# First attention in half blocks, with normalisation on GpSimd and the softmax's division moved to the result's rows

### What is the reference?

```python
x = x + _layernorm(_L0_attn_ref(_layernorm(x, axis=-1), wq, bq, wk, bk, wv, bv, wo, bo), axis=-1)
...
def _L0_attn_ref(x, wq, bq, wk, bk, wv, bv, wo, bo):
    scale = jnp.asarray(K_DIM ** 0.5, x.dtype)
    Q = x @ wq + bq
    K = x @ wk + bk
    V = x @ wv + bv
    scores = jnp.einsum('bqk,bsk->bqs', Q, K) / scale
    row = jnp.arange(S)[:, None]
    col = jnp.arange(S)[None, :]
    mask = col <= row + 1
    scores = jnp.where(mask, jnp.asarray(-1000000000.0, scores.dtype), scores)
    attn = jax.nn.softmax(scores, axis=-1)
    out = jnp.einsum('bqs,bsk->bqk', attn, V)
    return out @ wo + bo
```

### Which lines change?

TensorE's program of a block becomes a sequence of half blocks: the scores of the next block's two halves are put between the products of the current one, and the transposition and the projections run two blocks ahead. The probabilities stay undivided; the reciprocal of the row sums multiplies the result's rows, in the operation that adds the bias, now one for each of the four tiles. GpSimd normalises the input of all but the first two blocks, and the result of all but the last two; VectorE does those. The statistics run three blocks ahead. The input comes in three transfers: 4, 4 and 24 tiles.

```diff
--- before.py
+++ after.py
@@ -160,8 +160,8 @@
 
     def pre_statistics(self, dve, n, s):
 
-        if isinstance(n, int) and n < 2 and self.stage.first:
-            dve.wait_ge(self.core.x_loaded, 16 * n + 16)
+        if isinstance(n, int) and n < 3 and self.stage.first:
+            dve.wait_ge(self.core.x_loaded[n], 16)
         for t in range(self.tiles):
             ins = dve.bn_stats(self.pre_st[:, s, t, :], self.tile(n, t))
         ins.then_inc(self.pre_stats_done, 1)
@@ -764,86 +764,106 @@
         xnT, qT, kT = sb("xnT", [128, 2, 512]), sb("qT", [128, 2, 512]), sb("kT", [128, 2, 512])
...
                 def body(n, s, first, last):
-                    pe.wait_ge(q_done, n + 1)
-                    pe.wait_ge(k_done, n + 1)
-                    for b in range(2):
-                        if not first:
-                            pe.wait_ge(pT_done, 2 * n + b - 1)
-                        for h in range(2):
-                            at = b * SEQ + h * 128
-                            ins = pe.matmul(by_half(S[b])[:, h, :], qT[:, s, at:at + 128],
-                                            kT[:, s, b * SEQ:b * SEQ + SEQ], start=True, stop=True)
-                        ins.then_inc(s_full, 1)
+                    prob_transpose(n, 0)
                     if not first:
                         result(n - 1)
-                    pre_transpose(n + 1, 1 - s)
                     if not last:
-                        project(n + 1, 1 - s)
-                    pe.wait_ge(v_done, n + 1)
-                    for b in range(2):
-                        pe.wait_ge(p_done, 2 * n + b + 1)
-                        for k in range(2):
-                            for h in range(2):
-                                ins = pe.transpose(S[b][:, k * SEQ + h * 128:k * SEQ + h * 128 + 128],
-                                                   prob[:, b, h, k * 128:k * 128 + 128], core.ident[:, :])
-                        ins.then_inc(pt_full, 1)
-                    for b in range(2):
-                        pe.wait_ge(pT_done, 2 * n + b + 1)
-                        if b == 0:
-                            wait(pe, oT_done, n)
-                        for k in range(2):
-                            ins = pe.matmul(by_half(O)[:, b, :], v[:, s, 2 * b + k, :], probT[:, b, k, :],
-                                            start=k == 0, stop=k == 1)
-                        ins.then_inc(o_full, 1)
-
-                pre_transpose(0, 0)
+                        pre_transpose(n + 2)
+                        values(n + 1)
+                    outputs(n, 0)
+                    if not last:
+                        scores_of(n + 1, 0)
+                    prob_transpose(n, 1)
+                    if n + 2 < count:
+                        queries_keys(n + 2)
+                    outputs(n, 1)
+                    if not last:
+                        scores_of(n + 1, 1)
+
+                pre_transpose(0)
                 for signal, c in core.loaded(name):
                     pe.wait_ge(signal, c)
-                project(0, 0)
+                queries_keys(0)
+                values(0)
+                pre_transpose(1)
+                for b in range(2):
+                    scores_of(0, b)
+                queries_keys(1)
                 blocks(pe, count, body)
...
                 def body(n, s, first, last):
-                    copy_xnT(n + 1, 1 - s)
-                    exps(n, 0)
-                    exps(n, 1)
+                    copy_probT(n, 0)
                     if not last:
-                        qk(n + 1, 1 - s)
-                    for b in range(2):
-                        eng.wait_ge(pt_full, 2 * n + b + 1)
-                        if not first:
-                            eng.wait_ge(o_full, 2 * n + b - 1)
-                        eng.activation(probT[:, b, :, :], by_half(S[b]), ACT.Copy).then_inc(pT_done, 1)
+                        copy_xnT(n + 2)
+                    copy_probT(n, 1)
+                    if not last:
+                        exps(n + 1, 0)
+                    if n + 2 < count:
+                        qk(n + 2)
                     eng.wait_ge(o_full, 2 * n + 2)
                     wait(eng, y_full, n)
                     eng.activation(oT[:, :, :], by_half(O), ACT.Copy).then_inc(oT_done, 1)
-
-                copy_xnT(0, 0)
+                    if not last:
+                        exps(n + 1, 1)
+
+                copy_xnT(0)
                 for signal, c in core.loaded(name):
                     eng.wait_ge(signal, c)
-                qk(0, 0)
+                qk(0)
+                copy_xnT(1)
+                exps(0, 0)
+                qk(1)
+                exps(0, 1)
                 blocks(eng, count, body)
...
-                def copy_v(n, s):
-                    dve.wait_ge(proj_full, 3 * n + 3)
+                def statistics(n):
+                    wait(dve, norms.xn_done, n - 1)
+                    if n == count:
+                        dve.wait_ge(norms.yn_free, 3)
+                    norms.pre_statistics(dve, n, n % 2)
...
+                    wait(dve, exp_done, 2 * n + b - 1)
...
-                def probabilities(n, b):
-                    dve.wait_ge(exp_done, 2 * n + b + 1)
-                    dve.reciprocal(inv[:, b, :], total[:, b, :]).then_inc(inv_done, 1)
-                    dve.wait_ge(inv_done, 2 * n + b + 1)
-                    for h in range(2):
-                        ins = dve.tensor_scalar(prob[:, b, h, :], prob[:, b, h, :], inv[:, b, h:h + 1], None, ALU.mult)
-                    ins.then_inc(p_done, 1)
-
-                def add_bias(n, s):
+                def invert(n):
+                    dve.wait_ge(exp_done, 2 * n + 2)
+                    dve.reciprocal(inv[:, n % 2, :, :], total[:, n % 2, :, :]).then_inc(inv_done, 1)
+
+                def scale_and_bias(n):
+
+
                     dve.wait_ge(y_full, n + 1)
+                    dve.wait_ge(inv_done, n + 1)
                     wait(dve, norms.yn_done, n)
-                    bias = w["L0a_bo"][:, :].rearrange("p (o f) -> p o f", o=1).to_broadcast([128, tiles, D])
-                    dve.tensor_tensor(y[:, :, :], by_tile(Y), bias, ALU.add).then_inc(y_biased, 1)
+                    for t in range(tiles):
+                        ins = dve.scalar_tensor_tensor(y[:, t, :], by_tile(Y)[:, t, :], inv[:, n % 2, t // 2, t % 2:t % 2 + 1],
+                                                       w["L0a_bo"][:, :], ALU.mult, ALU.add)
+                    ins.then_inc(y_scaled, 1)
+                    norms.post_statistics(dve, n, n % 2, y, y_scaled)
+                    if n >= count - 2:
+                        norms.post_normalise(dve, n, n % 2, y)
 
                 def body(n, s, first, last):
-                    scores_of(n, 0)
-                    scores_of(n, 1)
+                    if n + 3 <= count:
+                        statistics(n + 3)
+                    if not last:
+                        copy_v(n + 1)
+                        scores_of(n + 1, 0)
+                    invert(n)
                     if not first:
-                        add_bias(n - 1, 1 - s)
-                    probabilities(n, 0)
-                    probabilities(n, 1)
-                    if not first:
-                        norms.post_statistics(dve, n - 1, 1 - s, y, y_biased)
+                        scale_and_bias(n - 1)
                     if not last:
-                        copy_v(n + 1, 1 - s)
-                        norms.pre_statistics(dve, n + 2, s)
-                    if not first:
-                        norms.post_normalise(dve, n - 1, 1 - s, y)
-                    if not last:
-                        norms.pre_normalise(dve, n + 2, s, xn_transposed)
+                        scores_of(n + 1, 1)
 
                 for n in range(2):
-                    norms.pre_statistics(dve, n, n)
-                    norms.pre_normalise(dve, n, n, xn_transposed)
+                    statistics(n)
+                    norms.pre_normalise(dve, n, n, None)
+                statistics(2)
                 for signal, c in core.loaded(name):
                     dve.wait_ge(signal, c)
-                copy_v(0, 0)
+                copy_v(0)
+                for b in range(2):
+                    scores_of(0, b)
                 blocks(dve, count, body)
-                add_bias(count - 1, (count - 1) % 2)
-                norms.post_statistics(dve, count - 1, (count - 1) % 2, y, y_biased)
-                norms.post_normalise(dve, count - 1, (count - 1) % 2, y)
+                scale_and_bias(count - 1)
 
             @block.gpsimd
             def _(pool):
                 core.weights.prefetch_converted(pool, name)
 
+                def prepare(n):
+                    norms.pre_rstd(pool, n, n % 2)
+                    if n >= 2:
+                        pool.wait_ge(xn_transposed, n - 1)
+                        norms.pre_normalise(pool, n, n % 2, None)
+
+                def finish(n):
```

(112 more changed lines are left out.)

3 lines of the change are left out of this document (2 added, 1 removed).

### What does the profiler show before the change?

How to read it: one execution, slowest core, us unless ns; L and a number is a source line. 1 busy time by engine, 2 the same in 40 slices (tenths; PEclk the granted TensorE clock), 3 DMA queues, 4 the chain that set the end, 5 groups by cost and what they waited for, 6 DMA issues and landing times. The chain is left out here.

```text
span 2341.1 us, 47787 instructions
## 1 busy us (share of the span) xinstructions
PE 2148.7 (92%) x18388; PEld 1289.1 (55%) x18404; DVE 1384.8 (59%) x3738; ACT 1094.2 (47%) x1779; POOL 705.8 (30%) x1411
## 2 busy tenths in 40 slices
PE   6786999999997999997899969999969999899998
PEld 4533777777775444443566644444436666444443
DVE  6955566666665555543788856777748888212211
ACT  3422455455553444442577753333326777433322
POOL 2233233333332001002567630010135675201000
PEclk9998999999999999999799989999978999999999
DMA  2001000000000000001333300000034333000000
GB/s 64 1 8 52 3 3 3 3 3 3 3 3 16 1 0 1 0 0 57 112 105 99 111 26 0 1 1 1 1 89 110 102 98 94 2 5 9 5 9 9
DMA packets 56035, 70.94 MB, mean 30 GB/s; under 512 B 8258, under 2 KB 43682, under 8 KB 55298
## 3 DMA queue, kind: packets, MB, share of 16 engines
q1 hardware_dynamic: 54978, 66.68, 10.0%
q0 software_dynamic: 832, 1.21, 0.2%
HBM read 52.88 MB, written 14.68 MB: 29 GB/s over the span
## 5 line engine op out<-in xcount | busy, mean ns | idle before, releaser
L1294 DVE TENSOR_REDUCE L3a_neg_max<-L3a_R 128x4 f32<-128x1024 f32 x128 | 154.7, 1220 | 35.6 <-PE L3a_R L1098 35.0
L1294 DVE TENSOR_REDUCE L2a_neg_max<-L2a_R 128x4 f32<-128x1024 f32 x128 | 154.7, 1220 | 34.9 <-PE L2a_R L1098 34.2
L379 PE MATMUL L1f_Y<-L1f_hidden,ffn_weights 128*128 128x512 f32 x320 | 163.1, 599 | 1.1 <-ACT L1f_cwT L599 1.1
L445 ACT ACTIVATE L2f_activated<-L2f_G,zero 128x512 f32<-128x512 f32 (+1 forms) x104 | 71.4, 687 | 188.1 <-PE L2f_C L370 145.0
L503 DVE TENSOR_TENSOR L1f_hidden<-L1f_C,L1f_activated 128x512 f32<-128x512 f32 x128 | 88.5, 691 | 119.3 <-ACT L1f_activated L445 118.3
L445 ACT ACTIVATE L1f_activated<-L1f_G,ffn_weights 128x512 f32<-128x512 f32 x128 | 87.9, 687 | 145.3 <-PE L1f_C L370 144.9
L1185 ACT ACTIVATE L2a_expT<-L2a_R,zero 128x1024 f32<-128x1024 f32 x128 | 139.9, 1111 | 33.9 <-PE L2a_R L1110 33.5
L1185 ACT ACTIVATE L3a_expT<-L3a_R,zero 128x1024 f32<-128x1024 f32 x128 | 139.9, 1111 | 32.0 <-PE L3a_R L1110 31.7
L495 DVE SCALAR_TENSOR_TENSOR L3f_hidden<-L3f_U,ffn_weights,L3f_activated 128x512 f32<-128x512 f32 x32 | 23.8, 746 | 214.6 <-ACT L3f_activated L445 214.4
L363 PE MATMUL L1f_G<-L1f_xnT,ffn_weights 128*128 128x512 f32 x280 | 143.0, 596 | 0.0
L1514 PE MATMUL L1a_G<-L1a_3R_R_and_4z_u,L1a_R_and_u 64*64 64x72 f32 x3072 | 123.1, 226 | 19.0 <-DVE L1a_3R_R_and_4z_u L1759 18.6
(11 more groups left out here) (483 smaller groups left out, 4860.6 us busy)
## 6 DMA issues: line engine op xcount, KB each, us to landing
L2a_q_stack<-L2a_scratch SPq DMA_DIRECT2D x32, 288.0 KB
L2a_k_stack<-L2a_scratch SPq DMA_DIRECT2D x96, 96.0 KB
L3a_q_stack<-L3a_scratch SPq DMA_DIRECT2D x32, 288.0 KB
L3a_k_stack<-L3a_scratch SPq DMA_DIRECT2D x96, 96.0 KB
L2a_scratch<-L2a_parts SPq DMA_DIRECT2D x32, 192.0 KB, 3.5
L3a_scratch<-L3a_parts SPq DMA_DIRECT2D x32, 192.0 KB, 3.6
ffn_weights<-in_L1f_w SPq DMA_DIRECT2D x2, 1024.0 KB, 6.7
ffn_weights<-in_L3f_h SPq DMA_DIRECT2D x2, 1024.0 KB, 7.6
```

Source lines behind the costliest of these rows:

```text
L379: ins = pe.matmul(Y[:, :], w, hid[0:items[k].rows, items[k].buffer, :], start=j == 0, stop=j == len(down) - 1 and not more)
L445: eng.activation(out, gate_bank(s, k)[0:it.rows, :], it.func, bias=core.zero[0:it.rows, :] if it.bias is None else it.bias, scale=1.0 if i ...
L1294: dve.tensor_reduce(nmax[:, n % 2, c // 4, c % 2, at:at + 4], src, AX.X, ALU.max, negate=True)\
```

### How long did it take before?

| | before |
|---|---|
| time, median of 3 runs | 2337.54 us (2337.52 to 2337.68) |
| time of the profiled execution | 2343.11 us |
| span in its profile | 2341.1 us |
| TensorE busy | 2148.7 us (92%) |
| VectorE busy | 1384.8 us (59%) |
| ScalarE busy | 1094.2 us (47%) |
| GpSimd busy | 705.8 us (30%) |
| mean granted TensorE clock | 0.964 |

### Did it help?

The edit hardly moved the run time (-0.45%).

The changed kernel took 2331.23 us (median of 16 runs, 2326.01 to 2334.79), the kernel before 2340.48 us beside it (16 runs, 2336.33 to 2346.98). The ratio is 0.9955, with a 95% interval from 0.9947 to 0.9963: faster by 10.5 us (8.7 to 12.4) by that ratio; the two medians differ by 9.3 us. That lies above the forecast range of 2314 to 2329 us, and the gain is smaller than the forecast 16.4 us. The profiled execution of the changed kernel took 2329.68 us, with a span of 2327.9 us (before 2343.11 and 2341.1) and a mean granted clock of 0.963 (before 0.964).

What follows compares the result with a forecast made beforehand. VectorE was taken to set the first attention's pace, at 12.56 us a block. Seven periods (14.4 us) and the start (about 2 us), with the drain unchanged, gave -16.4 us of 2337.54: 2321 us, range 2314 to 2329.

Steps and rivals of the forecast that it cites:

- the two normalisations taken from VectorE: First attention: input and result normalisations move to GpSimd; with the scaling of the probabilities, 4.7 us a block leave VectorE.
- the forecast's rival: First attention: GpSimd, in program order, delays VectorE and TensorE every block; 13.2 us a block, about 2342 us; slower: chance 0.03.
- seven periods: First attention, block to block: each of seven periods is 2.06 us shorter, 10.5 us instead of 12.56, together 14.4 us.
- start, to the first block's scores: Start of first attention: the second block's tokens, loaded apart, come earlier; first scores worked on about 2 us sooner.
- drain, from the last block's scores: End of first attention: VectorE's faster normalisation stays for the last two blocks, so the drain stays about as it was.
- The pace: First attention's middle: passes from VectorE to TensorE and GpSimd, both near 10.0 us; with 0.5 of waits, 10.5 a block.

### Why was the prediction right on the cause and wrong on the size?

**The cause.** VectorE set the pace of the first attention: it was 95% busy, with 11.9 us of work in a block of 12.56 us. The change takes work and waits from it, so that a block takes 10.27 to 10.67 us, and the stage ends at 114.50 instead of 127.84 us; the rest of the program takes the same in both traces (2213.3 and 2213.4 us). The runs bear out that VectorE's load sets the time until GpSimd's does. The new order alone left VectorE 96% busy and took 11.49 us a block; moving the division alone, in the old order, left it 94% busy at 11.74 us; both together gave 11.27 us at 90%. Once GpSimd normalises as well, GpSimd is 96% busy (29.73 of 31.03 us in three blocks), VectorE 79%, and putting the division back on the probabilities then costs only 0.2 us a block (10.52).

**The parts don't add.** A block is 1.07 us shorter with the new order alone and 0.82 us with the division alone, but 1.29 us with both. Up to the last scores, in one trace each, the order alone is worth 8.8 us and the division alone 8.3 us, but the two together 12.8, order and GpSimd's normalising 12.8, and all three 15.9. At the stage's end the same five are worth 7.7, 8.3, 12.1, 13.6 and 13.3 us: there the third part's 3 us shrink to 1.25 or vanish, since the drain took from 15.25 to 18.57 us in these traces. The timed gains are 6.8 us (4.2 to 9.4) for the order, 3.5 (0.5 to 6.6) for the division and 11.0 (7.7 to 14.3) for both; by themselves they are too coarse to show that the parts overlap.

The forecast counted most of the gain as the two normalisations taken from VectorE (3.3 of 4.7 us a block). That credit was too large: with them put back on VectorE, and the rest of the change kept, a block took 0.93 us more (11.27 against 10.34), the last scores came 3.1 us later, and the time was the same within the interval (0.9953, 0.9939 to 0.9967). Some 0.9 us of the 3.3 was a collision of VectorE's normalisation with GpSimd's addition to x, which the new order alone removes (the same four tiles took 2.05 us and then 1.11); and what else VectorE gains counts only down to the pace that GpSimd then sets. Moved to GpSimd alone, in the old order, the normalisations made the kernel slower: 1.0058 (1.0036 to 1.0079), the stage's end at 142.57 us. That was the forecast's rival, GpSimd's delay passed on through the program order, at work: TensorE waited 3.25 us and ScalarE 6.14 us for a normalised block. The changed kernel runs its statistics three blocks ahead and works in half blocks; which of the two keeps the delay from it, no run separates.

**Where the forecast's sum failed.** Marked by VectorE's work on the scores of each block's second half, the two traces give (the drain runs from the last of these to the stage's end):

| term | forecast, us | trace, us | from |
|---|---|---|---|
| seven periods | -14.4 | -14.7 | 86.96 to 72.25 |
| start, to the first block's scores | -2 | -1.2 | 24.84 to 23.68 |
| drain, from the last block's scores | 0 | +2.5 | 16.04 to 18.57 |
| sum | -16.4 | -13.3 | (rounded from -13.34) |

- The pace was right, and for the reason that the forecast gave for GpSimd: it had 10.5 us a block, from loads of 7.6 us on VectorE and 10.0 on both TensorE and GpSimd; measured were 8.2, 8.9 and 9.9. So GpSimd alone sets the pace, and not TensorE beside it.
- The start was taken for a wait on a transfer, which would end 2 us earlier if the second block's tokens came apart. With them back in the common transfer, the first scores came 0.6 us later, and the stage ended 0.2 us later. What holds the first scores with the change is TensorE: its projections of the first block run until 19.7 us, and the second block's transposition now stands ahead of the scores.
- "The drain stays as it was", put at 0 us, was the term that failed by most: it took 2.5 us more. In the last block TensorE idles 3.28 us for the transposed probabilities; ScalarE copies them only after the second half's exponentials, and those wait for VectorE. The granted clock then stands at 0.50 to the stage's end, and four groups take 7.28 us. With TensorE kept busy in that wait, they took 4.02 us and the drain 16.28 us. The size varies with the execution: after the same wait of 3.28 us the drain took 17.79 us in the kernel with one transfer for the rest of the input and 16.71 us in the one where VectorE normalises, where the clock came back. So the drain cost 0.7 to 2.5 us over the 16.04 us before (where the clock stood at 0.50 from 113.8 to 117.8 us and was back at 1.0 by 119.8), and the profiled execution of the change is the worst of the three.
- With the drain's 2.5 us and the start's 0.8 us the trace's gain falls 3.1 us short of the forecast. The absolute time also inherited its base: the forecast subtracted from 2337.54 us, the median of three runs, while the median of 16 was 2340.48, 2.9 us more. That alone is more than the 2.2 us by which 2331.23 lies above 2329; the gain of 10.5 us is inside what the range allowed (8.5 to 23.5).

**What stays open.** The two traces differ by 13.2 us, the timed runs by 10.5 (8.7 to 12.4). The part of the program that no kernel here changes took from 2210.2 to 2217.3 us in the nine traces, and executions of the changed kernel spread from 2326.0 us at a mean clock of 0.964 to 2334.8 at 0.961. One trace of each kernel can't tell where the missing 2 or 3 us of the gain lie. Part may be the new pace's own risk: in the execution with extra transpositions in the drain, a wait of 1.25 us for GpSimd, as in the changed kernel, was followed by a stretch at a clock of 0.58 that cost 1.4 us. That this is frequent was not shown.

### What carries over to other kernels?

When one engine sets the pace, count what each part of a change is worth with the other parts in place: here two reliefs that were worth 8.8 and 8.3 us alone were worth 12.8 together up to the last scores, and a third added 3, with another engine setting the pace by then. Work handed to a slower engine needs something to hide that engine's delay; without it, the same handover made this stage 14.7 us longer. Price the drain by itself: there the pipeline is empty, and a wait in it may cost TensorE its clock as well as its time. Read a drain in more than one execution before you credit its length to the change.

### What did the runs show of the hardware?

- VectorE's normalisation of the input took 2.05 us for four tiles in the old order and 1.11 us in the new one. In the kernel before it ran beside GpSimd's addition to x, except in the first three blocks, where nothing was yet to be added and it took 1.12 us:

```profile
82.66 2.05 DVE L188 TENSOR_SCALAR L0a_x_normed<-x_all,L0a_pre_mean_var,L0a_pre_rstd 128x128 f32<-128x128 f32 x4 [0.41 <-POOL L0a_pre_rstd L179]
```

```profile
82.60 1.27 POOL L237 TENSOR_TENSOR x_all<-x_all,L0a_y_normed 128x512 f32<-128x512 f32 x1
```

```profile
32.13 1.12 DVE L188 TENSOR_SCALAR L0a_x_normed<-x_all,L0a_pre_mean_var,L0a_pre_rstd 128x128 f32<-128x128 f32 x4 [1.40 <-POOL L0a_pre_rstd L179]
```

  With the new order alone no addition runs beside it:

```profile
63.81 1.11 DVE L188 TENSOR_SCALAR L0a_x_normed<-x_all,L0a_pre_mean_var,L0a_pre_rstd 128x128 f32<-128x128 f32 x4
```

  With the division alone moved the order is the old one, and the mean stays at 496 ns; in the new order, with VectorE normalising, it is 342 to 343 ns. So the reordering removed a collision that cost VectorE about 0.9 us in a middle block, where the order alone shortened the block by 1.07 us. The Trainium skill, page "SBUF — State Buffer", section "Who interferes with whom", says that VectorE in a two-port mode, which such a scaling can enter, and GpSimd lock each other out of a shared pair of ports for whole instructions; the trace agrees, by 2.05 against 1.11 us.
- The same normalisation of a 128x128 tile takes VectorE 0.28 us (1.11 us for four) and GpSimd 0.80. The Trainium skill, page "GPSIMD Engine Reference", section "4.1 Engine selection", calls operations with one input roughly line-rate on GpSimd; here, at this size, one tensor input with two scalars per row took 2.8 times VectorE's time, and the measurement decides.
- The granted clock of TensorE did not do the same after every wait of the same length. After 1.25 us of idling in block 6 it stayed at 1.0 in the changed kernel (below) and fell to 0.58 (88 to 92 us) in the run with the extra transpositions. After 3.28 us of idling in the last block it stood at 0.50 to the stage's end in the changed kernel, and came back to 1.0 two groups later where VectorE normalises.

```profile
88.14 0.66 PE L787 MATMUL L0a_T<-ident,L0a_x_normed 128*128 128x128 f32 x4 [1.25 <-POOL L0a_x_normed L188]
...
88.00:92.00 4.00, 3.72 (x24) 3.22 (x24) 1.23 (x2) 1.56 (x6) 3.82 (x7) 1.00 0.00 0
```
